# Layer-1 attention beside the experts: where the sums of scores of every fourth tile are made

## The diff under test

`on_pe` holds for the first twelve tiles only. Before, it also held for tiles 12, 16, ..., 60: 13 tiles, of which 12 have expert steps beside them. In these, VectorE now makes the sums, as in the three tiles between. The inverses of the softmax sums of the third group of four (tiles 8 to 11) move ahead of `denominators` in their tile, and a wait keeps the next group's sums from overwriting what the inverses read.

```diff
     def on_pe(g):
-        return g < G1 or g % TB == 0
+        return g < G1

             def denominators(g):
                 dve.wait_ge(b_a.sem, b_a.at(g, 1))
+                if g % TB == 0 and g:
+                    dve.wait_ge(b_rd.sem, b_rd.at(g // TB, 0))
                 own_at["den"] = own.add(v.tensor_reduce(den[...], A[g % 2]..., X, ALU.add))

@@ tile1 of VectorE
                 if 2 <= g < NTILE + 2 and on_pe(g - 2):
                     denominators(g - 2)
+                for i in range(NB):
+                    if late(i) and g == i * TB + TB + 1:
+                        inverses(i)
                 if 1 <= g <= NTILE and not on_pe(g - 1):
                     denominators(g - 1)
                 for i in range(NB):
-                    if g == i * TB + TB + late(i):
+                    if not late(i) and g == i * TB + TB:
                         inverses(i)
```

## The computation

```python
xn = _layernorm(x)
qkv = einsum('bnm,fm->bnf', xn, Wqkv).reshape(b, n, 16, 24)
q, k, v = qkv[..., :8], qkv[..., 8:16], qkv[..., 16:]
scores = einsum('bnhd,bngd->bnhg', q, k) / 8
out = einsum('bnhg,bngd->bnhd', softmax(scores), v)
s = einsum('bni,mi->bnm', out.reshape(b, n, -1), Wproj) + bproj
for e in range(8):                     # top 2 of 8, weight cw
    h = relu(xn @ w1[e] + b1[e])
    h = relu(h @ w2[e] + b2[e])
    g += cw[..., e:e+1] * (h @ w3[e] + b3[e])
x = x + s * silu(g)
```

## Where the time went without the edit

| what | before |
|---|---|
| median of 3 runs | 1137.35 us (1135.33 to 1138.12) |
| profiled execution, its own time | 1137.22 us |
| its span | 1135.4 us |
| TensorE matmul busy | 897.6 us (79%) |
| VectorE busy | 802.7 us (71%) |
| GpSimd busy | 584.1 us (51%) |
| ScalarE busy | 493.2 us (43%) |
| 750 to 850 us: TensorE, VectorE, GpSimd, ScalarE busy | 92.38, 78.00, 80.04, 59.08 of 100 us |
| granted TensorE clock there | 1.00 |

### One profiled run, no edit

How to read it: one execution, slowest core, us unless ns; L and a number is a source line. 1 busy time by engine, 2 the same in 40 slices (tenths; PEclk the granted TensorE clock), 3 DMA queues, 4 the chain that set the end, 5 groups by cost and what they waited for, 6 DMA issues and landing times.

```text
span 1135.4 us, 21484 instructions
## 1 busy us (share of the span) xinstructions
PE 897.6 (79%) x6453; PEld 780.8 (69%) x6454; DVE 802.7 (71%) x1507; ACT 493.2 (43%) x1428; POOL 584.1 (51%) x393
## 2 busy tenths in 40 slices
PE   0759999799999999917638844999999999999620
PEld 0335555599999999916617733888888888888520
DVE  6737777566666666659579953777778887778856
ACT  1325666444443443426502212555556655665121
POOL 0155554122222222233007874778888787778845
PEclk9879999899999999965568986999999999999865
DMA  9997000011111111160003112444555545552613
GB/s 254 232 214 124 28 28 21 15 32 36 37 35 35 33 32 34 31 150 1 1 0 99 43 46 74 111 136 128 139 146 140 144 132 140 139 133 58 148 37 111
DMA packets 117863, 98.65 MB, mean 87 GB/s; under 512 B 11993, under 2 KB 111205, under 8 KB 117792
## 3 DMA queue, kind: packets, MB, share of 16 engines
q1 hardware_dynamic: 108480, 80.84, 30.0%
q0 software_dynamic: 9312, 16.94, 4.8%
HBM read 65.76 MB, written 34.26 MB: 88 GB/s over the span
## 4 chain that ended last, share of the span: by engine, by line
PE 53%; issue 12%; DVE 11%; POOL 10%; DMA 6%; ACT 3%; SPq 3%; POOLq 0%; DVEq 0%; ACTq 0%
PE bank L1329 11%; PE bank L1340 11%; POOL xs L549 6%; PE bank L1450 5%; PE bank L1283 4%; PE bank L1284 4%; DMA gs<-work 3%; DVE bank L1040 3%; PE bank L1263 3%; DMA xs<-work 2%; PE bank L1382 2%; PE bank L1390 2%; PE bank L1376 2%; PE bank L1258 2%; SPq L417 2%
## 5 line engine op out<-in xcount | busy, mean ns | idle before, releaser
L531 POOL TENSOR_TENSOR work<-work 128x2048 f32<-128x2048 f32 x52 | 212.0, 4077 | 65.5 <-ACT work L722 46.4
L514 POOL DMA_INDIRECT gs<-work x72 | 71.1, 988 | 200.2 <-DVE work L963 196.0
L1450 PEld LDWEIGHTS bank<-ident,work 128*128 128x128 f32 x1024 | 116.7, 143 | 55.7 <-issue 37.9
L1450 PE MATMUL bank<-ident,work 128*128 128x128 f32 x1024 | 125.6, 277 | 32.0 <-DVE work L1072 23.1
L1033 DVE TENSOR_TENSOR work<-bank,work 128x2048 f32<-128x2048 f32 x64 | 145.9, 2280 | 0.2 <-ACT work L728 0.2
L1329 PE MATMUL bank<-work 128*128 128x128 f32 x1152 | 141.8, 277 | 0.0
L1340 PE MATMUL bank<-wts,work 128*128 x1152 | 140.2, 275 | 0.0
L1329 PEld LDWEIGHTS bank<-work 128*128 128x128 f32 x1152 | 136.0, 194 | 0.0
L1340 PEld LDWEIGHTS bank<-wts,work 128*128 128x128 f32 x1152 | 134.2, 192 | 0.0
L554 POOL DMA_INDIRECT gs<-work x91 | 91.0, 1000 | 21.0 <-issue 19.5
L549 POOL DMA_INDIRECT xs<-wts,pos_i x64 | 77.4, 1210 | 37.4 <-issue 19.2
(11 more groups left out here) (216 smaller groups left out, 1886.3 us busy)
## 6 DMA issues: line engine op xcount, KB each, us to landing
work<-in_wl SPq DMA_DIRECT2D x182, 193.5 KB, 2.7
wts<-gs SPq DMA_DIRECT2D x16, 512.0 KB, 7.2
xs<-work SPq DMA_DIRECT2D x13, 458.5 KB, 12.8
work<-xs SPq DMA_DIRECT2D x91, 65.5 KB, 2.5
xs<-work SPq DMA_DIRECT2D x8, 580.5 KB, 12.9
work<-xs SPq DMA_DIRECT2D x72, 64.5 KB
x_all<-in_x SPq DMA_DIRECT2D x8, 512.0 KB, 7.2
out<-x_all SPq DMA_DIRECT2D x8, 512.0 KB, 3.2
```

Of the source, the lines that this page charges most:

```text
L531: nc.gpsimd.tensor_tensor(av[g % 2].rearrange("p (g h d) -> p g h d", g=H, h=H), a_b, v_b, ALU.mult).then_inc(b_avp.sem, 1)
L1450: last = mm(banks[heads_bank(i)][:, t * P:(t + 1) * P], av[n % 2][:, g * P:(g + 1) * P], ident[:, :], is_transpose=True, start=(g == 0), s ...
```

## Forecast, written ahead of the run

No engine was taken to be full beside the experts; a ring through VectorE, TensorE and ScalarE sets the tile. About +9 us for 12 groups, +2 for tile 60 and -3 for relief gave 1145 us, range 1129 to 1155.

## Timing with the edit

The edit hardly moved the run time (+0.46%).

The changed kernel takes 1141.31 us (median of 7 runs, 1136.9 to 1144.67), the kernel before, run beside it, 1136.36 us (7 runs, 1134.51 to 1138.26): a ratio of 1.0046, 95% interval 1.0031 to 1.0062. That is 5 us slower. The profiled execution itself took 1144.67 us, the slowest of the seven, with a span of 1142.8 us.

A forecast was written before the change was run, and what follows sets the result against it.

The forecast's parts named there:

- the main mechanism: Attention beside experts: a ring through VectorE, TensorE and ScalarE sets the tile; VectorE's added reduction only fills idle time.
- the tiles beside experts: The 12 groups with experts: +0.1 us in the moved tile and +0.7 us in the next, about +9 us.
- tile 60: Tile 60, without experts: VectorE's extra reduction of 2.28 us comes nearly whole, +2 us.
- took off 3 by guess: Every fourth tile: GpSimd gets the exponentials earlier and TensorE has more room, put at -3 us.
- This ring: VectorE's last weighing, TensorE's second expert step, ScalarE's exponentials, VectorE's wait of 0.89 us: sets a tile of 7.30 us.
- the tile after: Tile behind each moved one: 6.62 us without the wait for exponentials, becomes 7.30 us like the others, +0.7 us.
- In the moved tile nothing is won: Every fourth tile: reduction, maximum, subtraction and weighing, 3.54 us, fill 3.14 idle and 0.27 of weighing, +0.1 us.
- The rival, TensorE as the limit: Beside experts, TensorE, 92% busy, limits: most of 1.9 us in 12 tiles won, about 1116 us; chance 0.22.

## Looking back

### Why the prediction was right, and where its sizes were off

The time rose by 5 us, from 1136.36 to 1141.31, where 8 were forecast; the direction and the main mechanism were right. That the size came near is partly luck. The forecast added 9 us for the tiles beside experts (its own terms, 0.7 and 0.1 us in 12 groups, make 9.7), 2 for tile 60, and took off 3 by guess. The 2 us did not come, and a loss at the start, which no term had, stood in for them.

**The main cause: VectorE's wait for the exponentials, in a tile that had been spared it.** VectorE sums the exponentials of the tile before ahead of its own score work; ScalarE makes them only behind the second expert step, and TensorE begins that step only when VectorE has done its last weighing. This ring sets the tile. Before the change every fourth tile's scores came late, by way of TensorE, so that the sum of their exponentials was put off by a tile, and the tile after ran through in 6.62 us (median of 11). With the sums on VectorE it waits like the others and takes 7.13 us; in 336 us beside the experts VectorE waits for the exponentials in 44 places instead of 32, for 41.5 us instead of 27.0. With the same work, but that one sum put off by a tile again, the kernel was 8 us faster than the changed one (0.9974 of the kernel before, instead of 1.0046), and these tiles took 6.40 us. So the loss lies in where the wait stands, not in the 2.28 us reduction that VectorE got: with that order kept, the same move of the sums gains 3 us instead of costing 5.

**In the moved tile nothing is won: right.** It was said that the reduction fills an idle time of 3.14 us, for +0.1 us. The tile went from a median of 7.88 to 7.77 us. TensorE's 1.9 us of transposes there had indeed held up VectorE, for 33.5 us in 12 places; in the changed kernel these waits are gone, and the reductions, 25.1 us more in that stretch, took the place.

**The tile after: right in kind, a little too large.** +0.7 us was forecast, the medians give +0.51. The forecast read 7.30 us for a tile with VectorE's sums from a single tile; the two kinds of such tiles that didn't change had medians of 7.87 and 7.43 us before. Over the 11 groups of four tiles between tiles 14 and 58, +0.51 us would make 5.6 us, and these groups as a whole rose by 2.25 us only, from 335.66 to 337.91. One relief that the traces show is that VectorE waited less for the buffers that GpSimd's scatters of the experts' outputs empty, 7 waits of 6.8 us in all instead of 14 of 10.1. The 3 us that were taken off for GpSimd and TensorE having more room are near this, but no row stood behind them.

**Tile 60: wrong.** In this tile, without experts, VectorE's extra 2.28 us were to come nearly whole, +2. The tile went from 3.11 to 6.18 us, but the next from 8.62 to 5.64, and the one behind it from 6.56 to 6.24: the next tile's wait of 2.47 us for TensorE's sums was gone, so nothing was lost. What was lost near the end stands elsewhere: 0.93 us in tile 58, the last with an expert step, where VectorE now waits 1.47 us before its last weighing, and 0.87 us behind the product of tile 63 (63.34 to 64.21 us). With the sum of the exponentials put off by a tile both were gone (7.26 us for tile 58, 63.26 us for the end); how they come about wasn't followed further.

**The start: missed.** From TensorE's first expert transpose to VectorE's product of tile 14 the trace shows 11.84 us instead of 8.97, a loss of 2.87 us, and no term of the sum had it. It is the same wait: VectorE stood until 702.73 us for the exponentials of tile 12, the first with experts beside it, behind two expert steps, with 2.28 us of weighed values and the next scores still to do. With tile 12 alone moved this start took 11.84 us again, with all others moved 8.97, and with the sum put off 9.43. TensorE's granted clock rose later too: it was 0.50, its lower level of 1.2 GHz, when the experts began behind an idle TensorE, and from 4 to 6 us behind the first expert transpose it was 0.75 before and 0.50 after. That doesn't explain the loss: with the sum put off it was 0.50 there as well. In the time the tile alone cost 0.9 us (-0.3 to 2.3), less than the trace shows at the start, and all the others together 2.9 us (1.3 to 4.3).

**The rival, TensorE as the limit: refuted.** TensorE was busy for 92% of the stretch from 750 to 850 us, and if it had been the limit, most of its 1.9 us of transposes in each of 12 tiles was to be won, for 1116 us. It got its time back (86%) and passed it waiting: its expert steps waited 26.2 us for VectorE's weighing in 300 us, 6.8 before. The Trainium skill, "Perfetto Trace Analysis", section "Identifying Performance Opportunities", says that improving a kernel generally means improving its most-contended engine. This case's runs disagree in part: TensorE was the busiest engine (92%; its weight loads alone 84.39 of 100 us, GpSimd 80.04), and yet it wasn't the limit, because a ring of waits was longer than any engine's work.

**Why the ring alone isn't all.** Behind the first ring lies a second of nearly the same length. When the sum of the exponentials was put behind the score work in every tile, the 41.5 us of waiting in 336 us vanished and 41.4 us of waiting for GpSimd's scatters appeared: four buffers for the experts' outputs weren't enough, and the kernel stayed at 1.0046 of the kernel before. With eight buffers as well it fell to 0.9683, 1101.6 us; with eight buffers and the old order it took 0.9985, 7 us less than the changed kernel. Only both together opened it. The same page of the Trainium skill, section "Optimization Strategy", says that the same gap repeating on an engine that should be saturated can mean too few buffers. The second gap agrees, as the eight buffers show; the first was one of order, and more buffers left it at 41.8 us.

What stays open: whether TensorE's sums in every fourth tile would still be better once both rings are open wasn't tried. Nor was the kernel before run with eight buffers, so it isn't shown how much of the 7 us that they take off the changed kernel they would take off that one. And the runs don't show what sets the 7.29 us of the longest tile there.

### What to carry to other kernels

Before moving work from the busiest engine, follow one period around its waits: if a ring of them is longer than any engine's work, as here, the move may only fill idle time, and what decides is where each wait stands in an engine's order. Put an operation that waits for another engine behind the work that doesn't need it. When a wait is taken away and the time stays, look for the wait of the same size that has taken its place, and open both at once before giving up on either.

### What was not expected

The two rings were nearly tied: with the first opened alone the eleven groups took 336.80 us instead of 337.91, and VectorE's waiting was 41.4 us instead of 41.5 in the same 336 us. Against the kernel before, each alone gave little or nothing (order alone 1.0046, as the change; buffers alone 0.9985), both together 3.2%. And a difference of order is reproduced closely: the stretch from the first expert transpose to the product of tile 14 took 8.97 us in both kernels with tile 12's sums on TensorE, and 11.83 to 11.84 us in all three that wait for its exponentials in the next tile.
